# Probability tiles summed by adding transfers, and values laid by head

## What was changed

Before, GpSimd adds eleven tiles of a task in ten additions and TensorE sums the other five (in the last task eight additions, and seven tiles on TensorE). Now five pairs of tiles are merged: a transfer issued by GpSimd adds the second tile of the pair onto the first, inside `probs`, 1 MB each. GpSimd then makes nine additions in a new order, and TensorE sums tile 15 alone; the last task has three pairs, seven additions and five tiles on TensorE. A merge waits for the second tile's exponentials and for the first tile's product with the values; the addition of the first tile and the reuse of the second tile's slot wait for the merge. The closing sum, `total`, is unchanged. Besides, values lie in scratch by batch and head, are written by one transfer per block in place of two, with four VectorE instructions in place of two, and are read by one transfer per head in place of four.

```diff
--- before.py
+++ after.py
@@ -300,7 +300,7 @@
         newton = sb("newton", [P, TB * H])
         hi = sb("hi", [P, 4, NB], F32R)
         lo = sb("lo", [P, 4, NB], F32R)
-        v2 = sb("v2", [P, TB, D])
+        v2 = sb("v2", [P, H, TB, DH])
 
         BLOCKS = B * E
 
@@ -417,13 +417,12 @@
                         sp.dma_start(scr["lo"][row, :, cols], lo[:, j, :].bitcast(F32)).then_inc(sem("lo_stored"), 16)
                     for half in range(2):
                         sp.wait_ge(*emptied("v2", n, half))
-                    for k in range(KD):
-                        sp.dma_start(scr["v"][8 * b + 4 * k + e, :, :, :], v2[:, :, k * P:k * P + P])\
-                            .then_inc(sem("v2_stored"), 16)
+                    sp.dma_start(scr["v"][b, :, :, e, :].rearrange("h p n -> p h n"),
+                                 v2[:, :, :, :].rearrange("p h t d -> p h (t d)")).then_inc(sem("v2_stored"), 16)
                 sp.wait_ge(sem("resid_stored"), 16 * resid_before(BLOCKS))
                 sp.wait_ge(sem("hi_stored"), 16 * qk_before(BLOCKS))
                 sp.wait_ge(sem("lo_stored"), 16 * qk_before(BLOCKS))
-                sp.wait_ge(sem("v2_stored"), 32 * BLOCKS)
+                sp.wait_ge(sem("v2_stored"), 16 * BLOCKS)
 
             @block.tensor
             def _(pe):
@@ -969,13 +968,15 @@
 
                 def values(n):
                     if n:
-                        dve.wait_ge(sem("v2_stored"), 32 * n)
+                        dve.wait_ge(sem("v2_stored"), 16 * n)
                     for half in range(2):
                         dve.wait_ge(*filled("v2", n, half))
-                        dve.tensor_tensor(v2[:, 2 * half:2 * half + 2, :],
-                                          bank_of("v2", n, half)[:, :].rearrange("p (a b) -> p a b", a=2),
-                                          fv_b[:, :].unsqueeze(1).broadcast_to([P, 2, D]), ALU.add)\
-                            .then_inc(emptied("v2", n, half)[0], 1)
+                        for tile in range(2):
+                            ins = dve.tensor_tensor(
+                                v2[:, :, 2 * half + tile, :],
+                                bank_of("v2", n, half)[:, tile * D:tile * D + D].rearrange("p (h d) -> p h d", h=H),
+                                fv_b[:, :].rearrange("p (h d) -> p h d", h=H), ALU.add)
+                        ins.then_inc(emptied("v2", n, half)[0], 1)
 
                 def turn(n):
                     now, old, new, far = n < BLOCKS, n >= 1, n + 1 < BLOCKS, n + 2 < BLOCKS
@@ -1081,10 +1082,19 @@
 
 
     def by_pe(g):
-        return [11, 12, 13, 14, 15] if g < TASKS - 1 else [7, 9, 11, 12, 13, 14, 15]
+        return [15] if g < TASKS - 1 else [11, 12, 13, 14, 15]
+
+
+
+    def merged(g):
+        return [(1, 2), (4, 5), (6, 7), (9, 10), (12, 13)] if g < TASKS - 1 else [(1, 2), (4, 5), (6, 7)]
+
+    def merge_after(g):
+
+        return {0: 0, 1: 1, 3: 2, 5: 3, 7: 4} if g < TASKS - 1 else {0: 0, 1: 1, 3: 2}
 
     def by_pool(g):
-        return [kt for kt in range(KT) if kt not in by_pe(g)]
+        return [0, 3, 1, 8, 4, 6, 11, 9, 14, 12] if g < TASKS - 1 else [0, 3, 1, 8, 4, 6, 9, 10]
 
     NADD = len(by_pool(0)) - 1
 
@@ -1218,10 +1228,9 @@
                     for n, part in enumerate(("hi", "lo", "hi")):
                         sp.dma_start(ks[slot[m]][DH * n:DH * n + DH, :].bitcast(F32), scr[part][row, cols, :])\
                             .then_inc(sem(f"k_loaded{slot[m]}"), 16)
-                    for e in range(E):
-                        sp.dma_start(vs[slot[m]][:, TB * e:TB * e + TB, :],
-                                     scr["v"][8 * b + 4 * (h // 4) + e, :, :, cols])\
-                            .then_inc(sem(f"v_loaded{slot[m]}"), 16)
+                    sp.dma_start(vs[slot[m]][:, :, :].rearrange("p k d -> p (k d)"),
+                                 scr["v"][b, h, :, :, :].rearrange("p e n -> p (e n)"))\
+                        .then_inc(sem(f"v_loaded{slot[m]}"), 16)
 
                 def load_residuals(g):
 
@@ -1333,7 +1342,7 @@
                     pe.wait_ge(sem("unit_emptied"), sem_base(g) + s + 1)
                     if kt == 0:
                         for m in sorted(set(load_of[g])):
-                            pe.wait_ge(sem(f"v_loaded{slot[m]}"), 64 * round_of[m])
+                            pe.wait_ge(sem(f"v_loaded{slot[m]}"), 16 * round_of[m])
                         if g:
                             pe.wait_ge(sem("o_copied"), g)
                     for j in range(QB):
@@ -1458,6 +1467,9 @@
                         kt, j = unit[1], unit[2]
                         old = (kt - RING) % KT
                         of = g if kt >= RING else g - 1
+                        for p, (first, second) in enumerate(merged(of)):
+                            if j == 0 and old == second and of >= 0:
+                                act.wait_ge(sem(f"merged{p}"), 16 * (of + 1))
                         if j == 0 and of >= 0 and old in by_pool(of):
                             act.wait_ge(sem("pool_added"), NADD * of + max(by_pool(of).index(old), 1))
                         act.wait_ge(sem("unit_done"), count)
@@ -1491,15 +1503,34 @@
 
                 def turn(g):
                     acc = prob_sum[:, g % 2, :]
+
+                    def made(kt):
+
+                        s = (seq_last if g == TASKS - 1 else seq).index(("scores", kt, QB - 1))
+                        pool.wait_ge(sem("unit_emptied"), QB + NU * g + s + 1)
+
+                    def merge(p):
+                        first, second = merged(g)[p]
+                        made(second)
+                        pool.wait_ge(sem("pv_done"), KT * g + first + 1)
+                        pool.dma_start(probs[:, first % RING, :], probs[:, second % RING, :],
+                                       accum_op=ALU.add).then_inc(sem(f"merged{p}"), 16)
+
+                    if 0 in merge_after(g):
+                        merge(merge_after(g)[0])
                     for n in range(1, len(by_pool(g))):
                         kt = by_pool(g)[n]
-                        s = (seq_last if g == TASKS - 1 else seq).index(("scores", kt, QB - 1))
-                        pool.wait_ge(sem("unit_emptied"), QB + NU * g + s + 1)
+                        made(kt)
+                        for p, (first, second) in enumerate(merged(g)):
+                            if kt == first:
+                                pool.wait_ge(sem(f"merged{p}"), 16 * (g + 1))
                         other = probs[:, by_pool(g)[0] % RING, :] if n == 1 else acc
                         pool.tensor_tensor(acc, other, probs[:, kt % RING, :], ALU.add)\
                             .then_inc(sem("pool_added"), 1)
                         if n == OUT_AFTER and g:
                             normalise(g - 1)
+                        if n in merge_after(g):
+                            merge(merge_after(g)[n])
                         pool.wait_ge(sem("pool_added"), NADD * g + n)
                 pool.memset(ident2[:, :], 0.0).then_inc(sem("zero"), 1)
                 pool.wait_ge(sem("zero"), 1)
@@ -1593,7 +1624,7 @@
         "hi": scratch("scr_hi", (B * 2 * 2, P, T)),
         "lo": scratch("scr_lo", (B * 2 * 2, P, T)),
 
-        "v": scratch("scr_v", (B * 2 * E, P, TB, P)),
+        "v": scratch("scr_v", (B, H, P, E, TB * DH)),
         "resid": scratch("scr_resid", (B * E, P, TB, D)),
     }
     token_stage(nc, a, scr, out)
```

## What the kernel has to compute

```python
B, T, D, H, E = 4, 2048, 256, 8, 4          # batches, positions, width, heads, experts
# q, k, v: (b, h, t, dh), projected expert by expert from a layer norm of h
attn = jnp.einsum('bhqd,bhkd->bhqk', q, k) * d ** (-0.5)
attn = jax.nn.softmax(attn, axis=-1)
attn_out = jnp.einsum('bhqk,bhkd->bhqd', attn, v)
# expert e (positions e*512 to e*512+511) then uses only the first d >> e columns
```

## Where the time went without the edit

| | before |
|---|---|
| time, median of 3 | 1777.21 us (1769.15 to 1779.11) |
| profiled execution's own time | 1779.63 us |
| its span | 1777.9 us |
| TensorE (PE) busy | 1667.3 us, 94% |
| VectorE (DVE) busy | 1232.1 us, 69% |
| GpSimd (POOL) busy | 1018.8 us, 57% |
| ScalarE (ACT) busy | 906.9 us, 51% |
| DMA packets | 163301, 116.64 MB, 101757 of them under 512 B |

### One profiled run, no edit

One profiled execution on the slowest core, in us unless ns is written; L12 is line 12 of the kernel. 1 busy time (PEld: TensorE's weight loads), 2 busy tenths in 40 slices (PEclk: granted clock), 3 DMA queues, 4 the chain that ended last, 5 costly groups with the idle time before them and its releaser, 6 DMA issues.

```text
span 1777.9 us, 31116 instructions
## 1 busy us (share of the span) xinstructions
PE 1667.3 (94%) x11872; PEld 1075.2 (60%) x11872; DVE 1232.1 (69%) x2988; ACT 906.9 (51%) x1778; POOL 1018.8 (57%) x518
## 2 busy tenths in 40 slices
PE   3699999999999999985799999999999999999997
PEld 2578887888888878774354554455545554455432
DVE  3467777777777777664687787678767877778730
ACT  2344554445554445442046565556655666556664
POOL 6734444444443320011348897688777977888785
PEclk8799999999999999996579999899999999999998
DMA  4313333223333322222814034213341143315000
GB/s 84 36 18 88 76 76 75 60 58 73 67 76 84 74 67 60 72 60 72 195 32 89 17 68 103 47 44 71 72 94 33 23 114 72 69 39 113 25 7 18
DMA packets 163301, 116.64 MB, mean 66 GB/s; under 512 B 101757, under 2 KB 136625, under 8 KB 159793
## 3 DMA queue, kind: packets, MB, share of 16 engines
q1 hardware_dynamic: 152400, 102.67, 23.4%
q0 software_dynamic: 9216, 11.16, 5.3%
q10 hardware_dynamic: 1536, 0.82, 0.2%
HBM read 66.37 MB, written 47.97 MB: 64 GB/s over the span
## 4 chain that ended last, share of the span: by engine, by line
PE 47%; DVE 2%; DMA 1%; ACT 1%; issue 0%; SPq 0%; POOLq 0%; ACTq 0%; DVEq 0%
PE ab L1394 15%; PE ab L1340 13%; PE ab L1309 12%; PE ab L1352 4%; DVE part_max L1523 2%; PE ab L1368 2%; DMA ks<-scr_hi 1%; PE ab L1323 1%; ACT probs L1464 1%; PE ab L1316 0%; DMA qs<-scr_lo 0%; SPq L1219 0%; DVE res L1560 0%; POOLq L1200 0%; ACTq L1472 0%
## 5 line engine op out<-in xcount | busy, mean ns | idle before, releaser
L1523 DVE TENSOR_REDUCE part_max<-ab 128x1 f32<-128x512 f32 x960 | 594.5, 681 | 174.7 <-PE ab L1309 174.1
L1464 ACT ACTIVATE probs<-ab 128x512 f32<-128x512 f32 x960 | 499.0, 602 | 330.8 <-PE ab L1394 330.8
L1499 POOL TENSOR_TENSOR prob_sum<-prob_sum,probs 128x2048 f32<-128x2048 f32 x133 | 609.0, 4579 | 11.5 <-ACT neg_rows L1437 1.8
L122 POOL DMA_INDIRECT emb<-in_emb,idx_blk x256 | 245.5, 959 | 339.5 <-PE tb L446 234.1
L1309 PE MATMUL ab<-ks,qs 96*128 96x512 f32 x960 | 404.6, 434 | 18.3 <-DMA qs<-scr_lo 11.7
L1394 PE MATMUL ab<-qs,ks 98*128 98x512 f32 x960 | 406.4, 429 | 5.0 <-ACT probs L1464 4.9
L1394 PEld LDWEIGHTS ab<-qs,ks 98*128 98x128 f32 x960 | 181.9, 191 | 226.2 <-ACT probs L1464 97.1
L1340 PE MATMUL ab<-probs,vs 128*32 128x512 f32 x1920 | 258.5, 611 | 0.0
L1309 PEld LDWEIGHTS ab<-ks,qs 96*128 96x128 f32 x960 | 191.5, 200 | 77.9 <-DVE part_max L1523 30.1
L1499 POOL TENSOR_TENSOR prob_sum<-probs 128x2048 f32<-128x2048 f32 x15 | 68.5, 4570 | 159.0 <-ACT probs L1464 159.0
L379 POOL TENSOR_SCALAR resid<-h,res_scale,shift 128x256 f32<-128x256 f32 x64 | 40.5, 645 | 190.7 <-DVE shift L875 190.2
(11 more groups left out here) (185 smaller groups left out, 2820.9 us busy)
## 6 DMA issues: line engine op xcount, KB each, us to landing
ks<-scr_hi SPq DMA_DIRECT2D x70, 256.0 KB, 4.8
scr_hi<-hi SPq DMA_DIRECT2D x52, 256.0 KB, 3.4
scr_lo<-lo SPq DMA_DIRECT2D x52, 256.0 KB, 3.7
ks<-scr_lo SPq DMA_DIRECT2D x35, 256.0 KB, 4.2
vs<-scr_v SPq DMA_DIRECT2D x140, 64.0 KB, 4.2
scr_v<-v SPq DMA_DIRECT2D x32, 256.0 KB, 3.2
qs<-scr_hi SPq DMA_DIRECT2D x112, 64.0 KB, 2.0
emb<-in_emb,idx_blk POOLq DMA_INDIRECT x256
```

The source lines that it names most:

```text
L122: pool.indirect_dma_start(emb[:, par, tile, ECOL[i]:ECOL[i + 1]], None, tables[i], bass.IndirectOffsetOnAxis(ap=idx_blk[:, par, i, tile:ti ...
L1464: act.activation(probs[:, kt % RING, j * 512:j * 512 + 512], score_bank[i % 3][:, :], ACT.Exp, scale=SCALE).then_inc(sem("unit_emptied"), 1)
L1499: pool.tensor_tensor(acc, other, probs[:, kt % RING, :], ALU.add)\
L1523: dve.tensor_reduce(part_max[:, r % 2, qt, j:j + 1], max_bank[i % 3][:, :], AX.X, ALU.max)\
```

## A guess before measuring

TensorE was taken to bound the kernel, near 1717 us if all kept up; instead GpSimd's 59.4 us loop at L = 7 adds 38 us over 14 tasks, the tail some 5 us: 1820 us, range 1722 to 1900.

## Timing with the edit

The kernel now needs 6.4% more time.

The changed kernel took 1896.32 us (median of 4, 1891.91 to 1899.07) beside 1778.16 us for the kernel before (4 runs). The ratio is 1.0644, with a 95% interval of 1.0608 to 1.0681: slower by about 118 us.

The account below looks back on a forecast made before the run.

Parts of the forecast that it names:

- 58 column sums fewer on TensorE save 60 us: TensorE's attention tasks: 19 column sums left of 77, at 1.04 us each; 60 us less, 4.2 us a task.
- a loop of 38.4 + 3 L us a task: GpSimd's additions, normalisation and three rounds of issue, transfer and addition; 59.4 us at L = 7, 2.7 more per task.
- the sum: The predicted GpSimd loop added up: 15.8 + 5.9 + 3 x (5.6 + L) us, L being the transfer time.
- the ring slot that the last addition frees: Tile 12's slot, needed by next task's tile 4 exponentials; five tiles at 3.15 us each follow before tile 8 is added.
- an adding transfer of 1 MB takes 6.5 to 8 us: GpSimd's merges: plain 1 MB about 5 us by slope, more because an addition also reads its destination.
- a task takes 56.7 us before the change: Attention stage: TensorE busy 56.70 of 56.70 us in one task; GpSimd started a task every 56.72 us.
- the new layout of the values costs and gives little: Values' loads and VectorE: single longer-piece loads give back little; two more instructions per half block cost little.
- The other side: Adding transfer near a plain copy's pace, about 5 us; loop 53.4 us, kernel near 1732 us; faster given 0.33.

## Looking back

### Why the prediction was right about the side and wrong about the size

**The main cause.** The change is slower by 118 us because of the order of GpSimd's program, which TensorE waits for in two places. First, the new order puts the normalisation of the previous task behind the addition of tile 8, while TensorE projects that output right beside tile 8: TensorE stops for 5.5 us in each of 14 tasks (78.1 us), and gets half its clock for the next 6 us (0.50, where it was 1.00 before the stop). This is the larger part. Second, three additions of a task wait in series for a 1 MB adding transfer issued just one addition earlier, and TensorE needs the last of them at tile 2 of the next task. In the changed kernel that held it for 22.3 us in 7 tasks; with the stop cured it held it for 151.6 us in all 14. Either one alone keeps a task over 63 us, so neither cure helps much by itself: with the normalisation one addition earlier alone the kernel took 1935.6 us, with the transfers one addition earlier alone 1872.1 us, and with both 1762.1 us, 134 us less, with the same work.

**Step: 58 column sums fewer on TensorE save 60 us, 4.2 us a task.** The count was right: TensorE has 464 fewer instructions. The saving exists, but the waits and the slower clock covered it. With both waits gone a task took 55.5 us, 2.6 less than the 58.0 before, and the kernel 15 us less (1762.1 beside 1776.9). Most of the rest of the 4.2 us went into TensorE's idle time: from 1000 to 1700 us it was idle 21.7 us there and 4.4 us in the kernel before, 1.4 us a task more. The largest part, 9.7 us in 8 waits, was for the transfer of the row maxima.

**Step: GpSimd's work fits but its order makes a loop of 38.4 + 3 L us a task, with L the time of an adding transfer.** Right in kind, as a second limit behind the stop. That transfer time stands three times in series was shown by halving the transfers: with the normalisation earlier, this took 1935.6 to 1785.7 us. The three rounds of issue, transfer and addition were well sized together, not each alone: from 1467.93 to 1508.82 in the changed kernel they took 11.7, 13.1 and 16.1 us, 40.9 in all, where the sum had 3 x 12.6 at L = 7. With the addition of tile 8 and the normalisation, this part of the loop took 42.9 us on average over 13 tasks, where the sum had 43.6.

**Step: the loop closes through the ring slot that the last addition frees (that of tile 12), and from there to tile 8 of the next task it takes 15.8 us.** This step failed. The prediction followed only ScalarE's wait for that slot, at tile 4. TensorE's own program was not searched for what it takes from GpSimd: the total at tile 2 and the normalised output at tile 8. From the end of a task's last addition to the start of the next task's addition of tile 8 it took 21.5 us on average over the same 13 tasks, not 15.8; where the total waited 4.1 us, for one, 22.5 us (1508.82 to 1531.35), with TensorE at half clock behind the wait. And the stop at the projection, which closes a loop of its own, was in no term at all. With it alone (transfers issued earlier, normalisation as changed) a task took 63.6 us; taking it away from there gave 110 us. The forecast was 2.7 us more a task, and 7.0 were measured: 59.4 us for the loop against 65.0. The 1896.3 us lie inside the range that was given, 1722 to 1900 us, by its width alone: even the longest transfer that was allowed for, 8 us, makes 62.4 us a task and about 1862 us.

**Step: an adding transfer of 1 MB takes 6.5 to 8 us.** Right: the median is 7.3 us. The term had no room for its collisions, though: beside the loads single ones took up to 14.7 us in the changed kernel.

**Step: a task takes 56.7 us before the change.** This was one task's figure. The mean of eleven was 58.0; three of them took 59.7 to 66.0. In the longest, TensorE waited 1.5 us for keys, and from 1110 to 1120 us it ran at a granted clock of 0.51.

**Step: the new layout of the values costs and gives little.** Right: alone it measured 1.0019, with an interval that holds 1. The attention stage began 8 us later in the changed kernel. It began 9.5 us later with the layout alone, and 6.2 us later with only the late normalisation and the old layout (one run), so at most a part of it is the layout's. It stays unexplained; the granted clock from 650 to 840 us was 0.91 in all three and 0.93 in the kernel before.

**The other side: an adding transfer of about 5 us, and 1732 us.** It would have cured only the series. Even with half transfers (4.6 us) and no stop the kernel took 1785.7 us, so 1732 us was out of reach with this order.

### What to carry to other kernels

Before work is put in a new order on one engine, list everything that the other engines wait for from it, not only the buffers it frees; a short step that moves behind a later one (here 1.3 us of normalisation behind the addition of tile 8) becomes a stop of the busiest engine. Put at least as much other work between the issue of a transfer and its use as it takes beside the heaviest traffic, not its median. When a cure changes little or makes it worse, look for a second wait that the first one hid, and take both away in one kernel.

### What the runs showed of the hardware

An adding transfer inside on-chip memory took at the shortest 4.5 us for 512 KB and 6.9 us for 1 MB. By these two sizes that is 2.4 us for each further 512 KB, or 524288 B / 2.4 us = 218 GB/s, behind a fixed 2.1 us. The Trainium skill, page "DMA: Bandwidth & Descriptors", section "Anatomy of one DMA", fits a transfer issued from GpSimd as 2.0 us plus bytes / 436 GB/s. The fixed part agrees with this case, and the adding transfer moved at half the page's rate.

Its issue is recorded with 0.87 us, but the addition behind it began 0.60 us after the issue did and took 4.80 to 4.91 us, where others took 4.5 to 4.6. Together that is some 0.9 us of GpSimd's time for each transfer.

A stop of TensorE of 5.5 us was followed by 6 us at a granted clock of 0.50, the lower of its two levels (1.2 GHz), though it was at 1.00 right before the stop. So each stop cost more than its length. The 14 stops are 79.2 us in the kernel with only the transfers earlier, and that kernel ran 110 us longer than the one without the stops; its same 11408 matmuls were busy for 1667.8 us, against 1628.6. The granted clock also fell without such a stop: in the kernel before it was 1.00 from 1090 to 1110 us and 0.51 in the 10 us after, with TensorE shown as busy throughout.
